# Attention outputs regrouped through memory, and score maxima taken from two banks in one instruction

## What was changed

For 24 images (QUEUE) the outputs are no longer transposed by TensorE: the evacuated tile is stored to memory, and four images are read back at once with one head of an image per partition. GpSimd multiplies by the inverses of the denominators and folds two halves with a difference; VectorE takes the extremes by two passes for each half of the channels. R units leave the ring for these images. Images 28 and 29 join DIRECT. Where two neighbouring units of the ring are scores of one image in neighbouring banks, VectorE reduces both in one instruction; that gives 181 pairs, 6 in each image from 6 to 29. The FFN weights are loaded in 25 pieces instead of 13 at other places, and the edges are read back later.

```diff
@@ -35,9 +35,9 @@
 BW = 132
 NOBODY = -3e38
 CHOSEN = 3e38
-DIRECT = [*range(OWN), B - 2, B - 1]
-LATER = [n for n in range(B) if n not in DIRECT]
-BATCHES = [LATER[8 * b:8 * b + 8] for b in range(4)]
+DIRECT = [*range(OWN), *range(B - 4, B)]
+BATCHES = [list(range(n, n + 4)) for n in range(OWN, B - 4, 4)]
+QUEUE = range(OWN, B - 4)
 HEADS = [2, 0, 1, 3, 1, 2, 0, 3, 2, 1, 0, 3, 2, 1, 0, 3]
 LEAD = 16
 ROW_SLOTS = (0, 1, 5, 6, 8, 10, 12, 14)
@@ -56,7 +56,7 @@
             ahead, c = n + (slot + LEAD) // 16, (slot + LEAD) % 16
             if ahead < B:
                 order.append(("scores", ahead, c))
-            if slot in (0, 8) and n > 0:
+            if slot in (0, 8) and n > 0 and n - 1 in DIRECT:
                 order.append(("outputs", n - 1, slot // 8))
             if slot == 4:
                 order.append(("maxima", n, 1))
@@ -70,6 +70,20 @@
 
 UNIT = score_bank_units()
 BANKS = 3
+
+
+def score_units_read_together():
+
+    pairs, last = set(), -2
+    order = sorted(UNIT, key=UNIT.get)
+    for k, (u, v) in enumerate(zip(order, order[1:])):
+        if k > last + 1 and k % BANKS < BANKS - 1 and u[0] == v[0] == "scores" and u[1] == v[1] and u[2] // 8 == v[2] // 8:
+            pairs.add(u[1:])
+            last = k
+    return pairs
+
+
+PAIRS = score_units_read_together()
 
 
 class Chain:
...
@@ -844,15 +870,37 @@
                     for j in Q_only:
                         sp.dma_start(Q_only[j][n % 2][32 * j:32 * j + 32, :, :], Q[n % 3][32 * j:32 * j + 32, :, :]).then_inc(s_only[n % 2], 16)
 
+                def put(n, h):
+
+                    sp.wait_ge(s_ot, 2 * n + h + 1)
+                    b, i = divmod(QUEUE.index(n), 4)
+                    sp.dma_start(outs[b, i, h].rearrange("w p q -> p w q"),
+                                 ot[h][:, :, :].rearrange("p u (s q) -> p (u s) q", s=2)).then_inc(s_put[h], 16)
+
+                def get(b):
+
+                    for h in range(2):
+                        sp.wait_ge(s_put[h], PUT + 64 * (b + 1))
+                    if b > 0:
+
+                        sp.wait_ge(s_taken, TAKEN + 4 * b)
+                    sp.dma_start(gathered[:, :, :], outs[b].rearrange("i h w (j x) q -> (i h w j) x q", j=J)[:, 0:D + 1, :]).then_inc(s_get, 16)
+
                 for n in range(B):
+                    if n - 3 in QUEUE:
+                        put(n - 3, 1)
                     place(n)
                     if n + 2 < B:
                         room(n + 2)
                         load(sp, n + 2)
-                    k = n - LOAD_FROM
-                    if 0 <= k < len(pieces):
+                    for b in range(len(BATCHES)):
+                        if n == BATCHES[b][-1] + 4:
+                            get(b)
+                    for k in LOADS.get(n, ()):
                         raw_, _, _, dram, cols = pieces[k]
                         sp.dma_start(flat(raw_)[:, cols], flat(dram)[:, cols]).then_inc(s_sl, 16)
+                    if n - 2 in QUEUE:
+                        put(n - 2, 0)
 
             @block.gpsimd
             def _(pool):
@@ -908,12 +956,27 @@
                     pool.wait_ge(s_hi, 2 * n + m + 1)
                     nc.gpsimd.tensor_tensor(part_of(1, m), maxima, part_of(0, m), ALU.subtract).then_inc(s_m, 1)
 
-                def scale_batch(b):
-
-                    cols = slice(256 * (b % 2), 256 * (b % 2) + 32 * len(BATCHES[b]))
-                    emptied(pool, "outputs", BATCHES[b][-1], 1)
-                    nc.gpsimd.tensor_tensor(most_of[:, cols], most_of[:, cols], rden_of[:, cols], ALU.mult).then_inc(s_batch, 1)
-                    nc.gpsimd.tensor_tensor(least_of[:, cols], least_of[:, cols], rden_of[:, cols], ALU.mult).then_inc(s_batch, 1)
+                def after_fold(b, step):
+                    if b > 0 or step > 0:
+                        pool.wait_ge(s_fold, FOLDED + 8 * b + step)
+
+                def scale_outputs(b, q):
+
+                    rows = gathered[:, 4 * q:4 * q + 4, :]
+                    if q == 0:
+                        pool.wait_ge(s_get, GOT + 16 * (b + 1))
+                        pool.wait_ge(s_rq, INVERTED + b + 1)
+                    after_fold(b, q + 2 * (q // 2))
+                    nc.gpsimd.tensor_tensor(rows, rows, rden_of.unsqueeze(1).broadcast_to([P, 4, P]), ALU.mult).then_inc(s_fold, 1)
+
+                def fold(b, h):
+
+                    pool.wait_ge(s_taken, TAKEN + 4 * b + 2 * h)
+                    after_fold(b, 4 * h + 2)
+                    nc.gpsimd.tensor_tensor(folded, gathered[:, 8 * h:8 * h + 4, :], gathered[:, 8 * h + 4:8 * h + 8, :],
+                                            ALU.subtract).then_inc(s_fold, 1)
+                    after_fold(b, 4 * h + 3)
+                    nc.gpsimd.tensor_scalar(folded, folded, BIG, 0.0, ALU.min, ALU.max).then_inc(s_fold, 1)
 
                 pool.wait_ge(s_rnd, 1)
                 nc.gpsimd.tensor_scalar(Q[0][:, 1::2, :], raw[0][:, 0:2, :], own1[:, 1:2], ownm[:, 1:2], ALU.mult, ALU.add).then_inc(s_qq, 2)
@@ -1095,7 +1166,7 @@
                                 PV(n - 1, 3, k)
                             else:
                                 keep_clock(nc, 2, pO[:, :, :], identb, pint[:, :, 0:256])
-                        if slot in (0, 8) and n > 0:
+                        if slot in (0, 8) and n - 1 in DIRECT:
                             R(n - 1, slot // 8)
                         if slot == 4:
                             Z(n, 1)
@@ -1121,8 +1192,10 @@
 
                 def evac(n, h):
                     act.wait_ge(s_pv, 4 * n + 2 * h + 2)
-                    if n > 0:
+                    if n - 1 in DIRECT:
                         filled(act, "outputs", n - 1, h)
+                    if n - 1 in QUEUE:
+                        act.wait_ge(s_put[h], PUT + 16 * (QUEUE.index(n - 1) + 1))
                     nc.scalar.copy(ot[h][:, :, :], pO[:, :, :]).then_inc(s_ot, 1)
 
                 act.wait_ge(s_rnd, 1)
@@ -1169,13 +1241,24 @@
                 nc.vector.scalar_tensor_tensor(esc[:, :], qsc[:, 0:1], D ** -0.5, qsc[:, 1:2], ALU.mult, ALU.mult).then_inc(s_qsc, 1)
 
                 def reduce(n, c):
-                    h = J * (c // J) + head_of(c)
-                    filled(dve, "scores", n, c)
+
+                    if (n, c - 1) in PAIRS:
+                        return
+                    count = 2 if (n, c) in PAIRS else 1
+                    heads = [J * (e // J) + head_of(e) for e in range(c, c + count)]
+                    bank = UNIT["scores", n, c] % BANKS
+                    filled(dve, "scores", n, c + count - 1)
                     if n >= 2 and c % 8 == 0:
 
                         dve.wait_ge(s_m, 2 * (n - 2) + c // 8 + 1)
-                    nc.vector.tensor_reduce(nm[n % 2][:, :, h], bank_of("scores", n, c)[:, :, :], AXX, ALU.max, negate=True).then_inc(s_free, 1)
-
+                    if count == 1:
+                        o, i_ = nm[n % 2][:, :, heads[0]], pS[bank][:, :, :]
+                    else:
+                        o = nm[n % 2][:, :, min(heads):max(heads) + 1:max(heads) - min(heads)].rearrange("p q u -> p u q")
+                        i_ = pS_all[:, bank:bank + 2, :, :]
+                        if heads[0] > heads[1]:
+                            i_ = i_[:, ::-1, :, :]
+                    nc.vector.tensor_reduce(o, i_, AXX, ALU.max, negate=True).then_inc(s_free, count)
 
                 def addq(n, m):
 
@@ -1189,44 +1272,42 @@
                 def by_head(n, h):
                     return outputs_at(n, h).rearrange("p (u e) -> p u e", e=32)
 
-                def cols_of(n, h):
-                    k = 32 * (LATER.index(n) % 16) + 16 * h
-                    return slice(k, k + 16)
-
                 def denominators(n, h):
                     filled(dve, "outputs", n, h)
-                    o = rden[h][:, :] if n in DIRECT else rden_of[:, cols_of(n, h)]
-                    nc.vector.reciprocal(o, by_head(n, h)[:, :, D]).then_inc(s_nc, 1)
+                    nc.vector.reciprocal(rden[h][:, :], by_head(n, h)[:, :, D]).then_inc(s_nc, 1)
 
                 def norm(n, h):
 
-                    dve.wait_ge(s_nc, 2 * n + h + 1)
                     k = 2 * DIRECT.index(n) + h
+                    dve.wait_ge(s_nc, k + 1)
                     out_ = attn_of(n)[:, :, P * h:P * h + P].rearrange("p t (u d) -> p t u d", d=D)
                     nc.vector.tensor_tensor_reduce(out_, by_head(n, h)[:, :, 0:D].rearrange("p (t u) d -> p t u d", t=2),
                                                    rden[h][:, :].rearrange("p (t u) -> p t u", t=2).unsqueeze(3).broadcast_to([P, 2, 8, D]),
                                                    1.0, -BIG, ALU.mult, ALU.max, omx[:, k:k + 1]).then_inc(s_free, 1)
 
                 def minimum(n, h):
+                    k = 2 * DIRECT.index(n) + h
                     emptied(dve, "outputs", n, h)
-                    k = 2 * DIRECT.index(n) + h
```

(118 more changed lines are left out.)

## What the kernel has to compute

```python
def _L0_attn_ref(x, qkv_w, qkv_b, proj_w, proj_b):
    # fake_quant(t): t rounded to 8 bits between min(t, 0) and max(t, 0) of the whole tensor
    xq = fake_quant(x, axis=-1)
    wq = fake_quant(qkv_w, axis=0)
    qkv = xq @ wq.T + qkv_b
    qkv = qkv.reshape(B, N, 3, H, D).transpose(2, 0, 3, 1, 4)
    q, k, v = (qkv[0], qkv[1], qkv[2])
    attn = jnp.einsum('bhnd,bhmd->bhnm', fake_quant(q), fake_quant(k)) * scale
    attn = jax.nn.softmax(attn, axis=-1)
    out = jnp.einsum('bhnm,bhmd->bhnd', attn, fake_quant(v))
    out = out.transpose(0, 2, 1, 3).reshape(B, N, C)
    oq = fake_quant(out)
    return oq @ fake_quant(proj_w, axis=0).T + proj_b
```

## The kernel as it stood

| what | before |
|---|---|
| median of 3 runs | 851.55 us (850.87 to 852.85) |
| profiled execution | 854.7 us, span of the slowest core 853.0 us |
| whole span, busy | PE 95%, VectorE 79%, ScalarE 62%, GpSimd 50% |
| 400 to 560 us, busy of 160 us | PE 156.53, VectorE 160.00, ScalarE 138.19, GpSimd 115.70 |
| granted TensorE clock, 240 to 700 us | 1.00 |
| chain that ended last, neg_max L1177 | 32% of the span |
| an image to the next, chain of waits | 415.60 to 427.41 us |

### Profiler output for the unedited kernel

The page is one execution under the profiler, slowest core; times in us unless marked ns, Lnnn a source line. Parts: engine busy times, 40 slices in busy tenths (PEclk is TensorE's granted clock), DMA queues, the critical chain, the costliest instruction groups (busy, mean ns, idle before and its releaser), DMA issues.

```text
span 853.0 us, 19520 instructions; the slowest of 8 cores (844.8 to 853.0 us)
## 1 busy us (share of the span) xinstructions
PE 812.3 (95%) x7399; PEld 526.3 (62%) x7406; DVE 671.5 (79%) x1476; ACT 528.8 (62%) x685; POOL 430.7 (50%) x592
## 2 busy tenths in 40 slices
PE   5899999998999999999999999999999899999996
PEld 5899999787884333333333333333333478888885
DVE  3777666497999999999999999999997645454434
ACT  3544444597881588888998888888888132332221
POOL 5338433164664745567787875655540413323333
PEclk9999999999999999999999999999999999999999
DMA  8765554069783444234432222212201001112221
GB/s 198 201 189 185 186 186 148 2 232 312 269 306 146 126 143 135 90 135 142 143 116 58 76 88 88 88 56 78 89 14 51 2 27 60 53 38 64 87 63 37
DMA packets 30892, 100.32 MB, mean 118 GB/s; under 512 B 4144, under 2 KB 6320, under 8 KB 30672
## 3 DMA queue, kind: packets, MB, share of 16 engines
q1 hardware_dynamic: 30800, 99.08, 36.0%
HBM read 67.54 MB, written 27.33 MB: 111 GB/s over the span
## 4 chain that ended last, share of the span: by engine, by line
DVE 48%; PE 40%; issue 6%; DMA 4%; ACT 1%; POOL 0%; POOLq 0%; SPq 0%; DVEq 0%; ACTq 0%
DVE neg_max L1177 32%; PE pc L486 16%; PE pA L1618 6%; PE pG L1596 6%; PE pU L1596 6%; DVE qT L1187 2%; DMA xin<-x 2%; DVE K L1220 2%; DVE pair_excess L683 2%; DVE K L1217 2%; DMA qkv_scratch<-vt 2%; DVE qkv_neg_min L671 1%; PE pq L570 1%; DVE vt L665 1%; DVE attn_own L681 1%
## 5 line engine op out<-in xcount | busy, mean ns | idle before, releaser
L1177 DVE TENSOR_REDUCE neg_max<-pS 128x2 f32<-128x512 f32 x512 | 320.3, 699 | 0.5 <-PE pS L980 0.5
L1119 ACT ACTIVATE probs<-pST,exp_scale 128x1024 f32<-128x1024 f32 x256 | 276.0, 1116 | 41.7 <-PE pST L1016 36.9
L1048 PE MATMUL pO<-probs,V 128*32 128x256 f32 x2048 | 163.0, 391 | 0.9 <-ACT ot L1126 0.9
L980 PE MATMUL pS<-K,Q 32*128 32x256 bf16 x518 | 100.3, 273 | 5.7 <-DVE neg_max L1177 1.9
L1422 POOL TENSOR_TENSOR prod_lo<-raw,prod_hi 128x512 fp32r<-128x512 f32 x36 | 46.8, 1301 | 110.8 <-ACT prod_hi L1491 110.8
L993 PE MATMUL pS<-K 128*128 128x256 bf16 x506 | 98.8, 277 | 3.8 <-DVE neg_max L1177 1.9
L1016 PE MATMUL pST<-qT,K 32*128 32x256 bf16 x1024 | 100.0, 272 | 0.0
L980 PEld LDWEIGHTS pS<-K,Q 32*128 32x128 bf16 x518 | 29.0, 92 | 90.9 <-DVE neg_max L1177 46.2
L309 POOL TENSOR_TENSOR gray_lo<-gray,gray_hi 128x516 fp32r<-128x516 f32 x32 | 41.7, 1303 | 83.0 <-ACT gray_hi L348 83.0
L907 POOL TENSOR_SCALAR neg_max_parts<-neg_max 128x16 bf16<-128x16 f32 x64 | 16.6, 260 | 130.6 <-DVE neg_max L1177 130.6
L1507 ACT ACTIVATE K<-pG 128x512 f32<-128x512 f32 x36 | 21.6, 599 | 98.4 <-PE pG L1596 98.4
(11 more groups left out here) (292 smaller groups left out, 1853.6 us busy)
## 6 DMA issues: line engine op xcount, KB each, us to landing
xin<-x SPq DMA_DIRECT2D x32, 768.0 KB, 4.7
raw<-qkv_scratch SPq DMA_DIRECT2D x32, 768.0 KB, 4.7
qkv_scratch<-qk SPq DMA_DIRECT2D x16, 1024.0 KB, 4.6
qkv_scratch<-vt SPq DMA_DIRECT2D x16, 512.0 KB, 5.5
weight_of_expert<-expert_weights_scratch SPq DMA_DIRECT2D x30, 256.0 KB, 3.2
K<-Q SPq DMA_DIRECT2D x64, 64.0 KB, 2.0
gate_raw<-gate_t SPq DMA_DIRECT2D x4, 576.0 KB, 6.0
up_raw<-up_t SPq DMA_DIRECT2D x4, 576.0 KB, 5.5
```

The source lines that it names most:

```text
L980: return nc.tensor.matmul(bank_of("scores", n, c)[:, qt, :], Q[r][rows, g, qt * P:qt * P + P], K[r][rows, g, :], start=True, stop=True)
L1048: last = nc.tensor.matmul(pO[32 * j:32 * j + 32, g % 2, :], V[r][:, kt, 8 * (g // 2) + 2 * j + g % 2, :], pr_[g % 2][:, j, kt, :], start=( ...
L1119: nc.scalar.activation(pr_[g % 2][:, 2 * h2:2 * h2 + 2, :, :], pST[h2][:, :, :, :], ACT.Exp, scale=esc[:, 0:1]).then_inc(s_exp, 1)
L1177: nc.vector.tensor_reduce(nm[n % 2][:, :, h], bank_of("scores", n, c)[:, :, :], AXX, ALU.max, negate=True).then_inc(s_free, 1)
```

## Measured

The edit cost 9.6% of the run time.

The changed kernel takes 934.39 us (933.8 to 934.51), the kernel before in the same comparison 852.2 us: 1.0956 times as long, 95% interval 1.0922 to 1.099. It is slower by 82 us, where 40 were forecast.

The account below looks back on a forecast made before the run. Full VectorE and TensorE, taking turns over a three-bank ring, were to bound attention: 13.4 us an image, 38 us more over 24 images, some 5 in images with transposed outputs and a few for folded extremes. Predicted 892 us, 80% between 858 and 910.

Parts of the forecast that it names:

- the time of an image: Attention, 24 of 32 images: pairs 7.3 us plus fills 6.1 us, 13.4 us an image, 1.6 more than before.
- the images that keep their outputs in the ring: Attention, images whose outputs TensorE still transposes through the ring: some 5 us more in all.
- the end of the stage: Behind the last attention images: the prediction gave no term for a loss there.
- a few: Attention: a few us more for folded extremes that delay a pair.
- What bounds the stage: Attention: VectorE and TensorE both full at 11.8 us an image, and pairs put the ring in the way.
- All six pairs of an image in one line, with fills between them: Attention: pairs can't overlap; six take 7.3 us and TensorE's fills between them 6.1 us an image.
- The gaps: Attention, fills between pairs: 0.46, 0.79 and 1.8 us, twice each, 6.1 us an image.
- Two consecutive pairs always share one bank: Three-bank ring: TensorE can't refill the shared bank before the first pair ends; VectorE can't start the second before its fill.
- What the removed work is worth: Attention: VectorE about 1.5 us off, 0.8 on, TensorE's transposes off; both engines would need about 10.7 us an image.
- the case that the pairs overlap: Attention: TensorE's steps shrink or the ring has slack; about 1.1 us an image gained, 826 us; chance of faster 0.17.

## Looking back

### Why the prediction had the side right and the size wrong

The main cause of the loss is the reading of score banks in pairs, that is, the handover of two banks of three at once. With all of the change kept and each bank read by itself the kernel took 841.08 us instead of 934.39, and the kernel before with nothing but the pairs took 926.94 us instead of 852.62. It isn't the instruction over two banks: two ordinary instructions that together wait for both banks and together give them back took 933.4 us. Giving each bank back at once brought 878.75 us, waiting for each alone brought 862.75.

The kernel lost 82 us where 40 were forecast. Three terms were too small: the time of an image (18 us short over 24 images), the images that keep their outputs in the ring (13 us short), and the end of the stage (6.6 us, put at nothing). The terms that were written down also come to 38 and 5 us and "a few", at least 43, while the forecast of 892 us lies only 40 above the kernel before.

- **What bounds the stage.** The prediction read VectorE and TensorE as both full at 11.8 us an image, and took the ring of three banks between them for the thing that the pairs would upset. That was right: in the changed kernel both were idle for over a fifth of the attention stage (busy 125.53 and 123.36 of 160 us), and the chain of waits went from pair to fill to pair.
- **All six pairs of an image in one line, with fills between them.** Right in structure, and the mechanism of the loss in the 24 images. Over one image the trace has six pairs of 1.24 us and six gaps that add up to 6.55 us.
- **The time of an image, forecast as 13.4 us, was 14.18.** This term of the sum was mis-sized, and cost the forecast the most. The pairs were put at 1.21 us and took 1.24 (7.44 instead of 7.3 in all). The gaps, put at 6.1 us in all, were 6.55: those put at 0.46, 0.79 and 1.8 us, twice each, were 0.54, 0.95 and 1.73 to 1.84. In the shortest, TensorE started 0.04 us after the pair's end and VectorE 0.50 us after that, where the prediction had 0.46 for both. Pairs and gaps make the 13.99 us of one image of the trace (414.54 to 428.53 us). The mean is 0.19 more; in the next image the chain shows a batch's inverse between two pairs, so my reading is that the batches' work delays pairs, which wasn't tried by itself. Over 24 images this is 56.0 us where 38 were forecast.
- **"Some 5 more in the images with R".** (R is the transposition of the outputs, which takes two units of the ring in these images.) The step that was furthest off in proportion. In seven images of this kind or next to them (0 to 4, 29 and 30, counted from one image's first maxima to the next's) 33 pairs are read, four or five an image, and 17.8 us were lost (12.5 and 5.3), 2.5 an image. Against single readings these pairs cost 16.8 us, 0.51 each, and the 144 of images 5 to 28 cost 73.6 us, 0.51 each too: a pair costs there what it costs elsewhere. The first two images had also run faster before (10.24 and 11.20 us) and rose to 14.40 and 13.51.
- **The tail was left out.** Behind the last images 6.6 us were lost. The last batch's passes on GpSimd stood ahead of the last maxima, TensorE waited 2.36 us for them, and the granted clock was 0.62 of full speed from 728 to 737 us, 0.50 from 731 us on. With single readings this loss was there as well (214.1 us from the last image's first maxima to the end, 207.0 before, and the same 2.36 us of waiting), and with the pairs alone it wasn't (206.9), so it belongs to the regrouping. How much of it the wait and how much the clock cost wasn't separated.
- **"Two consecutive pairs always share one bank" as the reason.** Too narrow. Two pairs an image with many units between them still cost 0.47 us each (863.59 against 841.08 us for 48 pairs; 0.41 by the traces of images 5 to 28). A pair by itself takes away the overlap: while two banks of three are held, TensorE can be only one unit ahead, and it stood idle for 0.62 us behind each of these pairs until the bank came free. (A ring of four banks, in which a pair would leave it two, wasn't tried.)
- **What the removed work is worth.** The prediction saw 10.7 us an image without the pairs' effect, and 826 us for the case that the pairs overlap. With single readings it was 11.11 us an image and 841.08 us, 0.9872 times the kernel before. That sum was added up wrong for VectorE: its own terms, 1.5 us off and 0.8 us on from 11.8, make 11.1, which is what was measured, with VectorE busy for 159.91 of 160 us. The longer end of the stage took 7 us of these images' gain of 17.5 away again.

The rest of the change is thus a gain of 1.3% that can't be seen in the changed kernel. With the pairs in it, the kernel took 926.94 us without the regrouping and 934.39 with it. The two differ in their pairs as well: without the outputs' units in the ring 6 pairs an image are found in place of 4 or 5. An estimate from the runs: the regrouping takes 0.73 us off an image (11.84 to 11.11), and 1.33 more pairs at 0.5 us put 0.67 back, so that both kernels need about the same for an image (14.16 and 14.18 us).

The Trainium skill, "Perfetto Trace Analysis", section "Optimizing Scalar/DVE Operations", says of ScalarE and VectorE: "Grouping and performing larger operations can improve throughput if the engine is saturated." It goes on that where these aren't saturated but cause bubbles on other engines, breaking instructions up may let work complete sooner. Before the change VectorE was saturated (160.00 of 160 us), so the first sentence seemed to apply; the runs show that grouping itself ended the saturation (125.53 us), and that the second sentence then held, 878.75 and 862.75 us against 933.4. The same section puts VectorE's data access at about 125 ns an instruction on PSUM. In the traces the instruction behind a pair of 1,223 ns starts about 1.15 us after it, and two single readings in a row take about 1.20 (0.60 from one start to the next), so by this estimate a pair saved about 0.05 us, less than the page's figure and a tenth of what the pair cost; the measurement decides.

### What to carry to other kernels

Before grouping readings of a ring, ask what the consumer holds while it reads and what it must wait for before it starts: grouping two of three buffers leaves the producer one, and the saving of an issue (0.05 us here) is set against a whole fill. If two engines are both near full, test any change to the handover by itself, since it can hide a gain made beside it (1.3% here). If a group is wanted all the same, keep the waits and the releases single: each of the two halves restored by itself took away over half of the loss.

### What the runs showed that had not been expected

- A pair costs even with no other near it (0.41 to 0.47 us), and the two halves of its handover cost more together (92.3 us) than by themselves (37.7 us for waiting for both banks first, 21.7 for giving both back last).
- A reciprocal of 128 values a partition takes 942 ns on VectorE, where a maximum over 512 takes 681 ns. The reason of its length wasn't tried here. The Trainium skill, "VectorE: DVE Perf Modes", section "First, the fixed hardware budget", describes reciprocal as an iterative division with a repeat count of 8, and the measured length agrees with a cost of several steps for each value: 7.4 ns a value, where the maximum takes 1.3.
- TensorE's idle 2.36 us in the tail were followed by matmuls of 0.61 us in place of 0.39, at a mean granted clock of 0.62 from 728 to 737 us. From the last image's first maxima to the end it was 6.6 us longer than before, more than the wait itself.
